# The output projection of a recurrent mixer: two of eight chunks of h as rounded halves

**Profiler page.** How to read it: one execution, slowest core, us unless ns; L and a number is a source line. 1 busy time by engine, 2 the same in 40 slices (tenths; PEclk the granted TensorE clock), 3 DMA queues, 4 the chain that set the end, 5 groups by cost and what they waited for, 6 DMA issues and landing times.

```text
span 2774.4 us, 29453 instructions
## 1 busy us (share of the span) xinstructions
PE 2729.0 (98%) x11072; PEld 2041.4 (74%) x11072; DVE 1511.6 (54%) x1618; ACT 1315.9 (47%) x2123; POOL 240.5 (9%) x316
## 2 busy tenths in 40 slices
PE   6899999999999999999999999999999999999999
PEld 4466655666555668888888888888888888888887
DVE  7999999999999975232242242233233223224222
ACT  6888888888889843231231331322222223123122
POOL 0111111211111101010010010100100101001000
PEclk9999999999999999999999999999999999999999
DMA  3011111112111222100110101101101011011000
GB/s 130 16 46 66 70 45 45 45 45 83 54 61 46 76 80 84 61 35 1 57 39 0 52 10 35 46 16 34 46 16 35 1 61 35 0 58 38 0 16 16
DMA packets 60260, 117.99 MB, mean 43 GB/s; under 512 B 4214, under 2 KB 4342, under 8 KB 60024
## 3 DMA queue, kind: packets, MB, share of 16 engines
q1 hardware_dynamic: 60152, 116.51, 12.2%
HBM read 82.95 MB, written 33.55 MB: 42 GB/s over the span
## 4 chain that ended last, share of the span: by engine, by line
PE 62%; ACT 0%; DMA 0%; DVE 0%; issue 0%; SPq 0%; POOL 0%; POOLq 0%; ACTq 0%; DVEq 0%
PE psum L1376 12%; PE psum L1378 12%; PE psum L1377 12%; PE psum L1426 8%; PE psum L1424 8%; PE psum L1425 8%; PE psum L1370 1%; DMA stage<-in_sw 0%; ACT xn L1520 0%; DVE sw_lo L1604 0%; DVE psum L1652 0%; SPq L1228 0%; DVE rows L1656 0%; DVE rows L1050 0%; DVE hid_lo L1629 0%
## 5 line engine op out<-in xcount | busy, mean ns | idle before, releaser
L1629 DVE TENSOR_TENSOR hid_lo<-psum,hid_hi 128x512 fp32r<-128x512 f32 x256 | 177.0, 692 | 515.7 <-ACT hid_hi L1510 515.7
L1622 DVE SCALAR_TENSOR_TENSOR psum<-psum,b_s,xn 128x512 f32<-128x512 f32 x128 | 97.2, 759 | 629.0 <-PE psum L1378 629.0
L544 PE MATMUL psum<-wout,h 128*128 128x512 f32 x960 | 419.3, 592 | 0.0
L1376 PE MATMUL psum<-xt_hi,sw_hi 128*128 128x512 f32 x1024 | 399.0, 390 | 0.4 <-ACT xn L1489 0.4
L1378 PE MATMUL psum<-xt_hi,sw_lo 128*128 128x512 f32 x1024 | 398.4, 389 | 0.0
L1377 PE MATMUL psum<-xt_lo,sw_hi 128*128 128x512 f32 x1024 | 398.3, 389 | 0.0
L544 PEld LDWEIGHTS psum<-wout,h 128*128 128x128 f32 x960 | 182.2, 190 | 217.8 <-issue 214.6
L1510 ACT ACTIVATE hid_hi<-psum 128x512 fp32r<-128x512 f32 x256 | 153.1, 598 | 361.2 <-DVE psum L1622 357.1
L1489 ACT ACTIVATE xn<-psum,b_s 128x512 f32<-128x512 f32 x128 | 88.3, 690 | 424.7 <-PE psum L1378 424.7
L1493 ACT ACTIVATE psum<-psum,b_r 128x512 f32<-128x512 f32 x128 | 84.7, 662 | 365.0 <-PE psum L1378 364.8
L512 PE MATMUL psum<-xt_hi,w_hi 128*128 128x512 f32 x512 | 240.3, 469 | 10.8 <-DVE xt_lo L819 10.8
(11 more groups left out here) (186 smaller groups left out, 4713.1 us busy)
## 6 DMA issues: line engine op xcount, KB each, us to landing
rows<-in_x SPq DMA_DIRECT2D x31, 1024.0 KB, 5.7
x_rows<-rows SPq DMA_DIRECT2D x16, 1024.0 KB, 4.3
stage<-in_w SPq DMA_DIRECT2D x64, 256.0 KB, 4.5
rows<-x_rows SPq DMA_DIRECT2D x16, 1024.0 KB, 5.5
out_rows<-rows SPq DMA_DIRECT2D x15, 1024.0 KB, 4.2
stage<-in_sw SPq DMA_DIRECT2D x24, 256.0 KB, 4.0
b_ex<-in_b_r SPq DMA_DIRECT2D x9, 256.0 KB, 5.7
wout<-in_w_out SPq DMA_DIRECT2D x1, 2048.0 KB, 9.8
```

What stands on the lines that cost most here:

```text
L544: mm = pe.matmul(bank, h[:, k // KC, k % KC, j * P:(j + 1) * P], wout[:, k], start=(k == 0 and not bias_first), stop=(k == HC - 1 and bias ...
L1376: pe.matmul(bank, w_hi[:, kc, at], xt_hi[:, kc], start=(kc == 0), stop=False)
L1629: dve.tensor_tensor(hid_lo[:, k % 2], bank, hid_hi[:, k % 2].bitcast(F32), ALU.subtract).then_inc(hid_lo_done, 1)
```

**Old kernel.**

| what | value |
|---|---|
| time, median of 3 | 2775.64 us |
| profiled execution, its own time | 2776.24 us |
| span of the profile | 2774.4 us |
| TensorE busy | 2729.0 us, 98% |
| VectorE busy | 1511.6 us, 54% |
| ScalarE busy | 1315.9 us, 47% |
| GpSimd busy | 240.5 us, 9% |
| granted TensorE clock, mean | 0.995 |

**Reference program.**

```python
xh = layernorm(x) @ w_in + b_in                       # 512 -> 1024
gate_x = sigmoid(block_diagonal(xh, w_gx, b_gx))      # 8 blocks, 128 -> 64
gate_a = sigmoid(block_diagonal(xh, w_ga, b_ga))
log_a = -8.0 * gate_a * softplus(a_real_param)
a = exp(complex(log_a, a_imag_param * gate_a))
xc = gate_x * complex(xh[..., :512], xh[..., 512:])
xc = sqrt(maximum(1.0 - exp(2.0 * log_a), 1e-06)) * xc
h = scan over time of  h[t] = a[t] * h[t-1] + xc[t]
y = concatenate([h.real, h.imag]) @ w_out + b_out     # 1024 -> 512
x = x + layernorm(y)
```

**Patch.** Chunks 0 and 1 of h (the first half of its real part) are no longer multiplied as float32. VectorE writes them as h_exact into a free part of the tile cross, ScalarE rounds them to h_hi, and VectorE subtracts to get h_lo; the first two chunks of the centred output weights are split once, into wout_hi and wout_lo. For these chunks the projection takes h_lo by wout_hi, h_hi by wout_hi and h_hi by wout_lo; the other six chunks stay as they were. The bias and the h_lo products of all four groups of 128 rows now come ahead of the rest. The carry into the next tile is taken in two instructions. The last tile's projection still takes float32 for all chunks, so the weights are put together again first. The instruction of VectorE that computes and clamps 1 - exp stays as it is. The diff, cut (the constant SPLIT is 2; new semaphores and renamed operands are left out):

```diff
...
         def sem(name):
             return keep_sems.enter_context(nc.semaphore(name))
 
+        def first_part(name, skip, shape):
+
+            with ExitStack() as there:
+                if skip:
+                    there.enter_context(nc.sbuf_tensor(name + "_skip", [P, skip], F32))
+                return there.enter_context(nc.sbuf_tensor(name, shape, F32R))
+
         win_hi, win_lo = shared.w_hi, shared.w_lo
         b_in = sb("b_in", [P, HC])
         b_gate = sb("b_gate", [P, HC])
...
         x_res = shared.rows[:, 1]
         xn, xt_hi, xt_lo = shared.xn, shared.xt_hi, shared.xt_lo
         wgate = sb("wgate", [P, HC, P])
-        bout_raw = sb("bout_raw", [2, D])
-        bout_hi = sb("bout_hi", [2, D], F32R)
+        wout_lo = sb("wout_lo", [P, SPLIT, D], F32R)
+        wout_hi = first_part("wout_hi", 0, [P, SPLIT, D])
         wout = sb("wout", [P, HC, D])
         xh = sb("xh", [P, 2, KC, T])
         tanh_x = sb("tanh_x", [P, KC, T])
...
         mag = sb("mag", [P, KC, T])
         sin = sb("sin", [P, KC, T])
         cos = sb("cos", [P, KC, T])
+        h_hi = first_part("h_hi", 0, [P, SPLIT, T])
         h = sb("h", [P, 2, KC, T])
+        h_lo = first_part("h_lo", KC * T, [P, SPLIT, T])
         cross = sb("cross", [P, 2, KC, T])
         ones = sb("ones", [P, T])
         ident = shared.ident
...
                         pe.wait_ge(shared.xt_lo_done, j + 1)
                     if j == 0:
 
-                        pe.wait_ge(h_done, 2 * t + 1)
+                        pe.wait_ge(h_lo_done, t + 1)
                     bank = out_bank(t, j)
-                    bias_first = j % 2 == 1
-                    if bias_first:
-                        pe.matmul(bank, ones_row[:], bout[:], start=True, stop=False)
-                    for k in range(HC):
-                        if j == 0 and k == KC:
-                            pe.wait_ge(h_done, 2 * t + 2)
-                        mm = pe.matmul(bank, h[:, k // KC, k % KC, j * P:(j + 1) * P], wout[:, k],
-                                       start=(k == 0 and not bias_first), stop=(k == HC - 1 and bias_first))
-                    if not bias_first:
-                        mm = pe.matmul(bank, ones_row[:], bout[:], start=False, stop=True)
+                    pe.matmul(bank, ones_row[:], bout[:], start=True, stop=False)
+                    for k in range(SPLIT):
+                        mm = pe.matmul(bank, h_lo[:, k, j * P:(j + 1) * P], wout_hi[:, k], start=False, stop=False)
+                    if j == G - 1:
+                        mm.then_inc(h_lo_used, 1)
+                pe.wait_ge(h_done, 2 * t + 2)
+                for j in js:
+                    at, bank = slice(j * P, (j + 1) * P), out_bank(t, j)
+                    for k in range(SPLIT):
+                        pe.matmul(bank, h_hi[:, k, at], wout_hi[:, k], start=False, stop=False)
+                        pe.matmul(bank, h_hi[:, k, at], wout_lo[:, k], start=False, stop=False)
+                    for k in range(SPLIT, HC):
+                        mm = pe.matmul(bank, h[:, k // KC, k % KC, at], wout[:, k], start=False, stop=(k == HC - 1))
                     mm.then_inc(out_done, 1)
 
             pe.wait_ge(ident_loaded, 16)
...
                     project_and_gates(t + 1)
                 if first(t):
                     pe.wait_ge(wout_centered, HC)
+                    pe.wait_ge(wout_lo_done, 1)
                     pe.wait_ge(dve_consts, 6)
 
             step(0)
...
             pe.wait_ge(tanh_done, 2 * HC * NT)
 
             def open_bank(j):
+                pe.wait_ge(wout_whole, 1)
                 pe.matmul(out_bank(LAST, j), ones_row[:], bout[:], start=True, stop=False)
 
             def chunk(j, c):
...
                                    bias=b_gate[0:64, n:n + 1], scale=0.5).then_inc(tanh_done, 1)
                     act.activation(tanh_a[to, n // 2], bank[64:128], ACT.Tanh,
                                    bias=b_gate[64:128, n:n + 1], scale=0.5).then_inc(tanh_done, 1)
+                    if r == TRANSPOSES_AFTER and not first(t):
+                        h_high(t - 1)
                     if r == TRANSPOSES_AFTER and last(t):
                         ffn_xt_high()
                     elif r == TRANSPOSES_AFTER and not first(t):
                         xt_high(t + 1, range(G))
                     if n % 2 == 1:
                         exps(t, n // 2)
+
+            def h_high(t):
+                act.wait_ge(h_exact_done, t + 1)
+                act.activation(h_hi[:], h_exact, ACT.Copy).then_inc(h_hi_done, 1)
 
             def exps(t, c):
                 act.wait_ge(tanh_done, 2 * HC * t + 4 * (c + 1))
...
                 dve.bn_aggr(wout_mv[:, k], wout_bn[:, k]).then_inc(wout_mean, 1)
             for k in range(HC):
                 dve.wait_ge(wout_mean, 2 + k)
-                dve.tensor_scalar(wout[:, k], wout[:, k], wout_mv[:, k, 0:1], None,
+                dve.tensor_scalar(wout_raw[:, k] if k < SPLIT else wout[:, k], wout[:, k], wout_mv[:, k, 0:1], None,
                                   ALU.subtract).then_inc(wout_centered, 1)
+            dve.wait_ge(wout_centered, HC)
+            dve.tensor_copy(wout_hi[:], wout_raw).then_inc(wout_hi_done, 1)
+            dve.wait_ge(wout_hi_done, 1)
+            dve.tensor_tensor(wout_lo[:], wout_raw, wout_hi[:].bitcast(F32), ALU.subtract).then_inc(wout_lo_done, 1)
 
             def turn_sums(t, cs):
                 for c in cs:
...
                 dve.tensor_tensor(turns[:], gain[:], sin[:], ALU.mult).then_inc(gsin_done, 1)
                 dve.wait_ge(gsin_done, t + 1)
                 wait(dve, h_done, 2 * t)
+                wait(dve, h_lo_used, t)
+                if first(t):
+                    dve.wait_ge(wout_lo_done, 1)
+                    dve.wait_ge(dve_consts, 6)
 
             def gain_cos(t):
 
...
                 wait(dve, out_done, G * t)
                 if first(t):
                     dve.wait_ge(win_lo_done, 2 * KC)
-                dve.wait_ge(carry_done, t + 1)
+                dve.wait_ge(carry_done, 2 * t + 1)
                 dve.wait_ge(mag_done, KC * (t + 1))
                 for ri in range(2):
                     dve.wait_ge(fwd_done, 2 * t + ri + 1)
...
                 dve.wait_ge(back_cross_done, t + 1)
                 dve.tensor_tensor(halves(h), halves(h), both(cos), ALU.mult).then_inc(back_mul_done, 1)
                 dve.wait_ge(back_mul_done, t + 1)
-                dve.tensor_tensor(h[:, 0], h[:, 0], cross[:, 1], ALU.subtract).then_inc(h_done, 1)
+                dve.tensor_tensor(h_exact, h[:, 0, 0:SPLIT], cross[:, 1, 0:SPLIT],
+                                  ALU.subtract).then_inc(h_exact_done, 1)
+                dve.tensor_tensor(h[:, 0, SPLIT:], h[:, 0, SPLIT:], cross[:, 1, SPLIT:], ALU.subtract).then_inc(h_done, 1)
                 dve.tensor_tensor(h[:, 1], h[:, 1], cross[:, 0], ALU.add).then_inc(h_done, 1)
+                dve.wait_ge(h_exact_done, t + 1)
+                dve.tensor_scalar(carry[:, 0, 0:SPLIT], h_exact[:, :, T - 1], keep_of(t), None,
+                                  ALU.mult).then_inc(carry_done, 1)
+                dve.wait_ge(carry_done, 2 * t + 2)
+                dve.wait_ge(h_hi_done, t + 1)
+                dve.tensor_tensor(h_lo[:], h_exact, h_hi[:].bitcast(F32), ALU.subtract).then_inc(h_lo_done, 1)
+
+            def keep_of(t):
+                return keep[:, slice(t + 1, t + 2) if isinstance(t, int) else bass.ds(t + 1, 1)]
 
             def keep_last(t):
 
                 dve.wait_ge(h_done, 2 * (t + 1))
-                at = slice(t + 1, t + 2) if isinstance(t, int) else bass.ds(t + 1, 1)
-                dve.tensor_scalar(carry[:], h[:, :, :, T - 1], keep[:, at], None, ALU.mult).then_inc(carry_done, 1)
+                dve.tensor_scalar(carry[:].rearrange("p r c -> p (r c)")[:, SPLIT:],
+                                  h[:].rearrange("p r c t -> p (r c) t")[:, SPLIT:, T - 1], keep_of(t), None,
+                                  ALU.mult).then_inc(carry_done, 1)
 
             def ffn_xt_low():
                 for j in range(G):
...
 
             def last_scans(c):
                 dve.wait_ge(out_done, G * LAST)
-                dve.wait_ge(carry_done, NT)
+                dve.wait_ge(carry_done, 2 * NT - 1)
                 dve.wait_ge(mag_done, KC * NT)
                 dve.wait_ge(fwd_done, 2 * NT)
                 for ri in range(2):
...
                 dve.wait_ge(back_mul_done, LAST + c + 1)
                 dve.tensor_tensor(h[:, 0, c], h[:, 0, c], cross[:, 1, c], ALU.subtract).then_inc(h_done, 1)
                 dve.tensor_tensor(h[:, 1, c], h[:, 1, c], cross[:, 0, c], ALU.add).then_inc(h_done, 1)
+
+            def whole_wout():
+                dve.wait_ge(out_done, G * LAST)
+                dve.tensor_tensor(wout[:, 0:SPLIT], wout_hi[:].bitcast(F32), wout_lo[:].bitcast(F32),
+                                  ALU.add).then_inc(wout_whole, 1)
+                dve.wait_ge(wout_whole, 1)
 
```

(29 more changed lines are left out.)

**Predicted.** VectorE was to replace TensorE as the pace: 59.05 to 59.3 us a tile, 3 to 4 us over 14 tiles; with weight split, hand-over and last projection about +5 us, so 2780.5 us, range 2772 to 2793.

**Effect.** The edit hardly moved the run time (+0.21%).

The changed kernel takes 2782.28 us (median of 20 runs, 2779.11 to 2784.05) against 2776.11 us for the one before on the same chip (20 runs): ratio 1.0021, 95% interval 1.0015 to 1.0027. It is slower by 6.2 us.

A forecast was written before the change was run, and what follows sets the result against it.

The forecast's parts named there:

- TensorE is the pace before the change: Mixer's steady state: TensorE busy for all of 73 us, sets 59.05 us a tile; VectorE just behind with 1.28 us wait.
- Three one-pass products save TensorE 1.3 us a tile: Output projection: a float32 product takes 0.85 us, three one-pass products 0.68; eight such per tile save 1.3 us.
- VectorE pays 1.5 us a tile: VectorE per tile: subtraction about 1.15 us, split of real half 0.07, second carry up to 0.22, waits about 0.1.
- I expect the wait to vanish and VectorE to become the pace: Steady-state tile: VectorE's 1.5 us exceeds its 1.28 us slack, giving 59.3 us a tile, 3 to 4 us over 14.
- ScalarE's additional copy, about 1 us, should fit into its idle time: ScalarE in each tile: the additional copy, about 1 us, was expected to fit into idle time.
- The split of the weights ahead of the second tile costs 1.7 us: Once, ahead of the second tile: VectorE's rounding and subtraction of the weights, perhaps 1.7 us.
- The hand-over costs up to 1.15 us and the last split projection gives 1.3 back: Hand-over to the feed-forward part: the addition costs 1.15 us, partly hidden; the last split projection returns 1.3.
- The opposite way that the prediction had named: Steady state: VectorE's additions cost about 1.0 us, its wait shrinks, 58.3 us a tile, 2766 us; faster by over 0.2%: 0.09.

**Why the prediction held in time and direction, and where its mechanism failed.**

The main cause of the loss is that a loop over two tiles became the pace: TensorE's projection and gates, then ScalarE's row of work up to the last exponential, then VectorE's work up to the low half of the transposed input, which releases TensorE again. It takes 118.74 us, 59.37 a tile, where TensorE alone had set 59.04 before. The change puts two new instructions on it, ScalarE's rounding copy of the two chunks (1.06 us) and VectorE's subtraction (1.14 us from its start to the next). With the copy alone cut to four elements a partition the kernel took 2775.2 us, a tile 59.01; with the subtraction alone cut, 2776.0 us and 58.85; with both cut, 2767.5 us and 58.44. With both in place it took 2782.3 us and 59.36, and 2776.1 us before the change. So it takes both to make the loss, which is gone with either of them cut, and the copy is the one that the prediction had put at nothing.

- **TensorE is the pace before the change: right.** With VectorE's clamp (1.15 us a tile) taken out of the kernel before, it took 2776.8 us, unchanged, at 59.04 us a tile.
- **Three one-pass products save TensorE 1.3 us a tile: nearly right.** The projection went from 28.0 us to 430.82 - 404.01 = 26.8 us, 1.2 less. None of it came out as time: TensorE, which had no wait before, now waits 1.11 and 1.60 us in turn for the low half of the input.
- **VectorE pays 1.5 us a tile: a little high.** Its work for a tile, the tile less its wait, was 59.04 - 1.27 = 57.77 us before and is 59.01 us with the additions, read where the copy was cut short, 1.24 more; where VectorE waited for no other engine in the changed kernel itself, a tile took 59.12.
- **"I expect the wait to vanish and VectorE to become the pace", 59.3 us a tile: this is the step that failed.** The tile came out at 59.36 us, but for another reason. VectorE alone would allow 59.01, so its additions just use up the slack it had. The wait for the last exponential stayed, 0.53 us in every second tile, and marks a loop over two tiles through TensorE, ScalarE's row and VectorE: 118.74 us. Cutting VectorE's subtraction by about 1.07 us took only 0.51 us off a tile, and cutting the copy by 0.85 us as well took off another 0.41: each counts half.
- **"ScalarE's additional copy, about 1 us, should fit into its idle time": the same failure from the other side.** The size was right, 1.06 us, the overlap was not. ScalarE was busy for 63.64 of 73 us before the change, but its idle time lies elsewhere. From the tanh piece at 339.85 us to the end of the last exponential at 350.05 us it has no gap over 0.05 us in the changed kernel, so the copy moves that exponential and, through it, the tile.
- **The split of the weights ahead of the second tile costs 1.7 us: wrong.** VectorE's last running sum of the first tile started at 54.41 us before and at 54.44 us after, in a second profile of the changed kernel (an execution of 2783.5 us, where the first profile is of one of 2779.1): the split lies in waits that were there. What the start does lose comes later in the first tile, from that running sum to the tile's carry: 2.9 us in the second profile (56.89 against 53.97), 1.8 in the first (55.74). In the second VectorE waits 2.93 us for the copy, where before it waited 1.36 us for the high half of the input, and then has the subtraction still to do. How much of the 2.9 is the lower clock of that execution (0.78 from 80 to 100 us, against 0.85 before and 0.88 in the first profile) was not separated.
- **The hand-over costs up to 1.15 us and the last split projection gives 1.3 back, together nearly nothing: not separated.** From the last carry to the end of the span three profiles, one of the changed kernel, one with the copy alone cut and one without the clamp, took 1837.6 to 1837.7 us with the granted clock from 960 to 980 us at 1.00, where the kernel before took 1839.4 and, without its clamp, 1838.4, at 1.00 too. So with the clock up the change gains 0.7 to 1.8 us there. At 0.91 the changed kernel took 1839.3 us and, with both new instructions cut, 1839.6; at 0.83, with the subtraction cut, 1841.1. So the gain is about lost again in executions in which the clock falls.

The total, about +5 us forecast, came out as 4.5 us for 14 tiles plus, in the second profile, 2.9 us in the first tile less 0.1 at the end, 7.3 us between spans; between medians it is 6.2 us. That the size was close is luck: two wrong steps (the pace and the weights) had nearly the right price. With VectorE's additions at their measured 1.24 us, the prediction's own sum would have given 59.01 us a tile and no loss there. The chances given, 0.45 for slower by over 0.2% and 0.46 for within 0.2%, could not be told apart by 1.0021 (1.0015 to 1.0027) either. The opposite way that the prediction had named was a faster kernel, with VectorE's additions at only 1.0 us, 58.3 us a tile and 2766 us. The kernel comes near that time only when both the copy and the subtraction are cut short (58.44 us, 2767.5 us).

The clamp that stays on VectorE is not what costs the time either. With it taken off the changed kernel VectorE had 1.15 us less to do, yet the kernel took 2776.8 us, 5.5 us less, where 1.15 us off each of 14 tiles would have been 16 us (an estimate), and no better than before the change: VectorE then waits 1.2 us a tile for ScalarE's copy, in a loop of one tile (projection and gates, copy, subtraction, low half of the input, projection) that takes 59.03 us.

The Trainium skill, "Perfetto Trace Analysis", section Identifying the Most-Contended Engine, advises to optimize the engine of highest occupancy first. By occupancy that is VectorE here, busy for 690.7 of the 700 us from 200 to 900 us in the changed kernel, against 603.8 for ScalarE and 436.1 for TensorE's weight loads, by which that section judges TensorE. The runs agree only in part: 1.15 us off VectorE at the clamp took 0.29 us off a tile (59.07 from carry to carry) and 5.5 us off the kernel, 0.85 us off ScalarE took 0.35 us off a tile and 7.1 us off the kernel, both against 59.36 and 2782.3.

**What to carry to other kernels.**

Where all engines are busy for most of the time (here VectorE 690.7, TensorE 683.8 and ScalarE 603.8 of 700 us), an engine's sum of durations gives only a bound. Follow the chain from a start of one instruction to the start of the same instruction one or two tiles later, across the engines that release each other. A wait that appears in every second tile was the sign of a loop over two tiles here, and an instruction that stands once on such a loop costs half its length a tile, as long as the loop is the pace. Whether an addition fits into idle time depends on where it is put: in a row with no gap that another engine waits for, it costs, though the engine is idle elsewhere. What the copy would cost at another place in ScalarE's row was not tried. A product split into high and low parts saves TensorE passes but puts a rounding and a subtraction, on two engines, in series ahead of the product; count both against the saving. Here the two, all but 0.2 us of each, cost 59.36 - 58.44 = 0.92 us a tile, and TensorE's 1.2 us turned into waits.

**What the runs showed of the hardware.**

The start-up of the same program takes a different time from one execution to another. Two executions of the changed kernel reached the end of the first tile at 108.5 and 111.3 us, with the granted clock from 20 to 40 us at 1.00 and 0.91 and from 80 to 100 us at 0.88 and 0.78 (means of stretches at the two levels, 1.2 and 2.4 GHz), while the later tiles took 59.36 us on average in both. The same two took 1837.7 and 1839.3 us from the last carry to the end, with the granted clock from 960 to 980 us at 1.00 and 0.91. TensorE had stood idle for 3.1 us just before in both, so the runs do not show why the clock fell in one of them only. A difference of some 4 us between single executions of this kernel can lie outside the 14 tiles alone.
